# Last stages shared between three engines, first two orders spread on chip, and the second layer's centre loads issued from ScalarE's queue

**Profiler page.** The page is one execution under the profiler, slowest core; times in us unless marked ns, Lnnn a source line. Parts: engine busy times, 40 slices in busy tenths (PEclk is TensorE's granted clock), DMA queues, the critical chain, the costliest instruction groups (busy, mean ns, idle before and its releaser), DMA issues. The chain is left out here.

```text
span 1426.0 us, 112351 instructions
## 1 busy us (share of the span) xinstructions
PE 1133.5 (79%) x51039; PEld 821.1 (58%) x51050; DVE 1030.5 (72%) x2629; ACT 720.3 (51%) x1417; POOL 749.5 (53%) x619
## 2 busy tenths in 40 slices
PE   3410397999999999679689999999999995164998
PEld 3300134676666766523478888888888883052443
DVE  7999596999999999868456666666666664845341
ACT  5620034666666666423467777777777772022330
POOL 4020014999999999411457777777676760010120
PEclk9755699999999999979799999999999997556999
DMA  7410462223222232266355555555555554002001
GB/s 224 152 30 4 104 144 52 72 73 77 70 72 72 74 76 60 50 150 129 79 127 144 142 143 143 144 144 141 145 144 145 137 136 91 0 3 60 1 1 30
DMA packets 95845, 135.03 MB, mean 95 GB/s; under 512 B 19741, under 2 KB 88953, under 8 KB 95737
## 3 DMA queue, kind: packets, MB, share of 16 engines
q1 hardware_dynamic: 83160, 109.70, 31.2%
q10 hardware_dynamic: 10048, 13.06, 4.3%
q0 software_dynamic: 2528, 11.01, 2.3%
HBM read 42.67 MB, written 4.26 MB: 33 GB/s over the span
## 5 line engine op out<-in xcount | busy, mean ns | idle before, releaser
L987 POOL TENSOR_TENSOR probs<-exps,point_inv 128x480 f32<-128x480 f32 x352 | 358.8, 1040 | 172.1 <-DVE point_inv L1238 162.2
L933 POOL TENSOR_TENSOR shared<-sorted_rows,centre 128x960 f16<-128x960 f32 x170 | 322.5, 1897 | 0.3
L1011 ACT ACTIVATE room<-ps_mapped 128x512 f32<-128x512 f32 x352 | 205.8, 595 | 77.2 <-PE ps_mapped L1124 77.1
L1156 PE MATMUL outs<-probsT,room 128*32 128x30 f32 x16896 | 227.2, 198 | 11.5 <-issue 10.5
L1018 ACT ACTIVATE probsT<-ps_probsT 128x512 f32<-128x512 f32 x352 | 189.7, 589 | 64.0 <-PE ps_probsT L1134 63.8
L1156 PEld LDWEIGHTS outs<-probsT,room 128*32 128x32 f32 x16896 | 196.8, 110 | 36.4 <-issue 28.9
L1134 PE MATMUL ps_probsT<-ident,probs 128*128 128x128 f32 x1408 | 191.3, 279 | 28.5 <-issue 25.7
L1225 DVE TENSOR_REDUCE row_max<-scores 128x32 f32<-128x320 f32 x176 | 84.6, 480 | 170.2 <-PE scores L1102 170.2
L1102 PE MATMUL scores<-by_head,apart_points 128*30 128x40 f16 x16896 | 184.3, 186 | 13.5 <-issue 7.4
L1102 PEld LDWEIGHTS scores<-by_head,apart_points 128*30 128x30 f16 x16896 | 161.6, 92 | 40.6 <-ACT apart_points L1049 18.9
L1134 PEld LDWEIGHTS ps_probsT<-ident,probs 128*128 128x128 f32 x1408 | 152.9, 142 | 41.1 <-issue 31.9
(11 more groups left out here) (327 smaller groups left out, 1401.2 us busy)
## 6 DMA issues: line engine op xcount, KB each, us to landing
by_head<-shared SPq DMA_DIRECT2D x704, 60.0 KB, 4.9
twice<-shared SPq DMA_DIRECT2D x258, 120.0 KB
ordered<-orders_scratch SPq DMA_DIRECT2D x30, 512.0 KB, 8.5
twice<-shared ACTq DMA_DIRECT2D x94, 120.0 KB, 2.6
centre<-feats_scratch SPq DMA_DIRECT2D x64, 128.0 KB
sorted_rows<-in_L_ffn_down_wq POOLq DMA_DIRECT2D x4, 896.0 KB, 4.8
sorted_rows<-in_L_ffn_gate_wq POOLq DMA_DIRECT2D x4, 768.0 KB, 6.0
sorted_rows<-in_L_ffn_up_wq POOLq DMA_DIRECT2D x4, 768.0 KB, 5.2
```

Of the source, the lines that this page charges most:

```text
L933: ins = eng.tensor_tensor(vectors[:, n % VSLOTS].rearrange("p (s c j) -> p s c j", s=STRIPS, j=WIN), unit_rows(sorted_rows, n), unit_centr ...
L987: gp.tensor_tensor(probs[:, n % 2, groups, 0:BLK].rearrange("p b (q j) -> p b q j", q=TRI), exps[:, n % 2, groups].unsqueeze(2).broadcast_ ...
L1011: sc.activation(mapped[:, n % 2, k * PER_MAP:(k + 1) * PER_MAP, :], ps_mapped[k % 2][:].rearrange("p (b o) -> p b o", o=O), ACT.Copy).then ...
L1156: ins = mm(outs[slot][go * O + oh * C:go * O + (oh + 1) * C, gh * DATA + e * BLK:gh * DATA + (e + 1) * BLK], mapped[:, slot, strip * SUBS ...
```

**Timings so far.**

| what | value |
|---|---|
| PE busy / DVE busy / ACT busy / POOL busy, whole span | 1133.5 / 1030.5 / 720.3 / 749.5 us |
| sort and prepare | start to 154.3 us |
| gathering of layer 0, of layer 1 | 154.3 to 230.7, 616.9 to 688.1 us |
| window attention of layer 1, first to last reduction of a unit (88 units) | 715.8 to 1192.7 us |
| PE busy in 716 to 940 us and in 940 to 1180 us | 215.1 of 224 us, 232.6 of 240 us |
| end of layer 1, mixing, attention over the batch | 1193.9 to 1290.0 us |
| in 1194 to 1291 us: PE / DVE / ACT / POOL busy | 38.8 / 60.5 / 12.7 / 5.0 us |
| in 1194 to 1291 us: mean granted clock | 0.55 |
| feed-forward: normalisation and split, then matmuls | 1290.8 to 1310.7, then to the end at 1426.0 us |
| ScalarE, a copy of 128x512 f32 from PSUM; an exponential of 128x320 f32 | 0.595 us; 0.471 us |
| one issue of a centre load (128 KB), 64 in all | 0.682 us of the issuing queue |

**Reference program.**

```python
# x: (16, 32, 512); xattn, attn and ffn in turn, each on a layer-normed x
x = x + xattn(ctx_4096, layernorm(x), ...)
x = x + attn(layernorm(x))
x = x + ffn(layernorm(x), gate_wq, gate_scale, up_wq, ...)

def xattn(coords, feats, ...):
    inds_list = [windows(argsort(key)) for key in four_space_filling_keys(coords)]   # window of 10
    # layer 1 and 2: gather the neighbours of each point by the four orders, self-attention among the
    # 10 neighbours per head (16-bit inputs, f32 arithmetic), linear, 1x1 convolution
    h = lrelu(instance_norm(h, (2, 3))); feats1 = h1.max(-1); feats2 = h2.max(-1)
    f3 = concatenate([feats, feats1, feats2], axis=1)
    h3 = einsum('oc,bcn->bon', W_conv3, f3)
    return lrelu(instance_norm(h3, (2,)))

def attn(x):                    # q: (L, B, C): for each position, attention over the 16 of the batch
    q = transpose(x, (2, 0, 1))
    prob = softmax(einsum('lnc,lmc->lnm', q, q) / sqrt(c))
    return x + transpose(einsum('lnm,lmc->lnc', prob, q), (1, 2, 0))

def ffn(x, ...):                # dequantised weights, 512 -> 1792 -> 512
    return down(silu(gate(x)) * up(x))
```

**Change tried.** It does six things. (1) At the end of the sort, the orders of batches 0 and 1 are spread over the 128 partitions by one matmul each (a one-hot row against the orders) and copied from PSUM by ScalarE and VectorE, so that both layers begin with two orders on chip; of the other orders the first is awaited alone before the next is issued; TensorE waits for a quarter of the one-hot matrix, not the whole. Some fills by GpSimd come ahead of the first weight load. (2) In layer 1 the loads of the next pair's centre are issued from ScalarE's queue. (3) The loads for the last block of layer 1 are issued during its last units, and the mean's matmul no longer waits for them. (4) In that block ScalarE does the normalisations (as scale and bias), GpSimd the residual addition, VectorE the bending and statistics; the queries are shared by ScalarE (7 batches) and VectorE (9), and VectorE makes the first stage tile. (5) The mask matmul of the small attention has bf16 operands. (6) The normalisation ahead of the feed-forward is shared by VectorE and ScalarE, and the split's copies are reordered.

```diff
-                if n == 2:
+                if n == 0:
...
+            act.wait_ge(ident_ready, 1)
+            nc.scalar.activation(one_hot[:], g["ident"][0:ROWS, 0:ROWS], ACT.Copy).then_inc(one_hot_ready, 1)
+            for b in range(2):
+                for m in range(2):
+                    act.wait_ge(spread_ready, METHODS * b + m + 1)
+                    nc.scalar.activation(g["first_orders"][:, b, m], turned[m][:].rearrange("p c n -> p (c n)"), ACT.Copy)\
+                        .then_inc(on_scalar, 1)
...
+            pe.wait_ge(one_hot_ready, 1)
+            pe.wait_ge(order_ready, 1)
+            pe.wait_ge(middle_ready, RT)
+            for b in range(2):
+                for m in range(METHODS):
+                    if b:
+                        pe.wait_ge(on_scalar if m < 2 else on_vector, m % 2 + 1)
+                    row = one_hot[:, m * B + b:m * B + b + 1].broadcast_to([ROWS, P])
+                    mm(turned[m][:].rearrange("p c n -> p (c n)"), row, order[:], start=True, stop=True).then_inc(spread_ready, 1)
...
+            for b in range(2):
+                for m in range(2, METHODS):
+                    dve.wait_ge(spread_ready, METHODS * b + m + 1)
+                    vec.tensor_copy(g["first_orders"][:, b, m], turned[m][:].rearrange("p c n -> p (c n)")).then_inc(on_vector, 1)
...
-        early = 2 if layer == 1 else 0
+        early = 2
...
+                if b == early:
+                    sp.wait_ge(order_in[b], 16)
...
-                pe.wait_ge(hot_ready, 4 * (b + 1))
                 for c in range(4):
+                    pe.wait_ge(hot_ready, 4 * b + c + 1)
...
+def load_tail(engine, g, sorted_rows):
+
+    first, w_mix, x_rows = tail_tiles(sorted_rows)
+    for copy in range(2):
+        engine.dma_start(w_mix[:, :, copy, :], g["w_mix"].rearrange("o (k f) -> o k f", k=2)).then_inc(g["w_mix_in"], 16)
+    for t in range(RT):
+        some = g["feats"][0:64, t * BPT:(t + 1) * BPT, :]
+        for half in range(2):
+            engine.dma_start(first[64 * half:64 * half + 64, t * BPT:(t + 1) * BPT, :],
+                             some[:, :, half * STRIP:(half + 1) * STRIP]).then_inc(g["first_in"], 16)
+    for quarter in range(4):
+        engine.dma_start(x_rows[quarter * C:(quarter + 1) * C],
+                         g["x"][:, :, quarter * P:(quarter + 1) * P].rearrange("b c l -> c b l")).then_inc(g["x_in"], 16)
...
+        def load_next_centre(engine, n):
+
+            pair, u = divmod(n, UNITS)
+            if pair + 1 < PAIRS and u % 2 == 0 and u < 2 * HEADS:
+                if pair >= 2 and u == 0:
+                    engine.wait_ge(centre_in_ready, UNITS * (pair - 1))
+                load_centre(engine, g, layer, centres[(pair + 1) % CSLOTS], pair + 1, u // 2,
+                            centre_loaded[(pair + 1) % CSLOTS])
...
-                if pair + 1 < PAIRS and u % 2 == 0 and u < 2 * HEADS:
-                    if pair >= 2 and u == 0:
-                        sp.wait_ge(centre_in_ready, UNITS * (pair - 1))
-                    load_centre(sp, g, layer, centres[(pair + 1) % CSLOTS], pair + 1, u // 2,
-                                centre_loaded[(pair + 1) % CSLOTS])
+                if TURNED:
+                    load_next_centre(sp, n)
+            if layer == 1:
+                sp.wait_ge(vectors_ready, NUNITS)
+                load_tail(sp, g, sorted_rows)
...
                     double_heads(n + 2)
+                load_next_centre(act, n)
...
+            nc.gpsimd.tensor_copy(one_hot[:], g["ident"][:])
+            nc.gpsimd.tensor_copy(mask[:], g["apart"][:]).then_inc(mask_ready, 1)
+            pool.wait_ge(g["x_in"], 64)
+            for t in range(FOUR):
+                pool.wait_ge(x_bent, t + 1)
+                nc.gpsimd.tensor_tensor(of_four(x1, t), of_four(x_rows, t), of_four(x1, t), ALU.add).then_inc(x_added, 1)
+            pool.wait_ge(queries_ready, 2)
...
+            pe.wait_ge(aggregated, 1)
+            mm(of_batches[0], g["average"][layer][:], strip_stats[:, :, :, 0], start=True, stop=True).then_inc(mean_done, 1)
+            pe.wait_ge(g["w_mix_in"], 32)
             for kind in range(2):
                 nc.tensor.transpose(misc[:, kind * C:(kind + 1) * C], w_mix[:, kind].rearrange("o d f -> o (d f)"),
                                     g["ident"][0:C, 0:C])
             mm(misc[:, P:2 * P], g["average"][0][:], g["average"][1][:], start=True, stop=True).then_inc(w_turned, 1)
-            pe.wait_ge(aggregated, 1)
-            mm(of_batches[0], g["average"][layer][:], strip_stats[:, :, :, 0], start=True, stop=True).then_inc(mean_done, 1)
             pe.wait_ge(spread_ready, 1)
             mm(of_batches[1], g["average"][layer][:], strip_stats[:, :, :, 1], start=True, stop=True).then_inc(var_done, 1)
             pe.wait_ge(w_ready, 1)
+            pe.wait_ge(g["first_in"], 32 * FOUR)
...
-                    mm(banks[:, quarter, 0:ITS * 32], g["ident"][:], g["apart"][:], start=True, stop=False,
+                    mm(banks[:, quarter, 0:ITS * 32], one_hot[:], mask[:], start=True, stop=False,
...
+            act.wait_ge(shift_ready, 1)
+            for pair in range(PAIRS):
+                for gh in range(GH):
+                    ins = sc.activation(hmax[:, pair, gh], hmax[:, pair, gh], ACT.Identity,
+                                        bias=away_scaled[:, pair, gh:gh + 1], scale=rstd[:, pair, gh:gh + 1])
+                ins.then_inc(normed_ready, 1)
             q_newton.on_scalar(act, eps_ready, 2, 2)
+            mixed = products[:].rearrange("p t (b l) -> p (t b) l", b=4)
+            act.wait_ge(q_ready, 1)
+            for t in range(FOUR):
+                for b in range(4 * t, 4 * t + 4):
+                    ins = sc.activation(x1[:, b, :], mixed[:, b, :], ACT.Identity, bias=q_away[:, 0, b:b + 1],
+                                        scale=q_rstd[:, b:b + 1])
+                ins.then_inc(fused_ready, 1)
             q_newton.on_scalar(act, eps_ready, 3, 3)
+            act.wait_ge(q_ready, 2)
+            for b in range(ON_VECTOR, B):
+                ins = sc.activation(queries[:, b, :], x1[:, b, :], ACT.Identity, bias=q_away[:, 1, b:b + 1],
+                                    scale=q_rstd[:, b:b + 1])
+            ins.then_inc(queries_ready, 1)
...
+            def bend_mixed(t):
+                dve.wait_ge(fused_ready, t + 1)
+                vec.scalar_tensor_tensor(of_four(x1, t), of_four(x1, t), 0.2, of_four(x1, t), ALU.mult, ALU.max)\
+                    .then_inc(x_bent, 1)
+
+            bend_mixed(0)
             for t in range(FOUR):
-                for b in range(4 * t, 4 * t + 4):
-                    ins = vec.tensor_scalar(x1[:, b, :], mixed[:, b, :], q_mean[:, b:b + 1], q_rstd[:, b:b + 1],
-                                            ALU.subtract, ALU.mult)
-                ins.then_inc(fused_ready, 1)
-            dve.wait_ge(x_in, 64)
-            for t in range(FOUR):
-                dve.wait_ge(fused_ready, t + 1)
-                link(vec.scalar_tensor_tensor(of_four(x1, t), of_four(x1, t), 0.2, of_four(x1, t), ALU.mult, ALU.max))
-                link(vec.tensor_tensor(of_four(x1, t), of_four(x_rows, t), of_four(x1, t), ALU.add))
+                if t + 1 < FOUR:
+                    bend_mixed(t + 1)
+                dve.wait_ge(x_added, t + 1)
                 ins = take_stats(x1, t)
             join_quarters(1, ins)
-            for b in range(B):
+            for b in range(ON_VECTOR):
                 ins = vec.tensor_scalar(queries[:, b, :], x1[:, b, :], q_mean[:, b:b + 1], q_rstd[:, b:b + 1],
                                         ALU.subtract, ALU.mult)
             ins.then_inc(queries_ready, 1)
+            dve.wait_ge(queries_ready, 2)
+            whole = queries[:]
+            vec.tensor_copy(stage[:, 0], bass.AP(whole.tensor, whole.offset, [whole.ap[0], [1, SPAN], [QL, B]]))\
+                .then_inc(first_stage_ready, 1)
...
+            def normalise(t):
+                for b in range(4 * t, 4 * t + 4):
+                    ins = nc.scalar.activation(normed[:, b, :], x2_quarters[:, b, :], ACT.Identity,
+                                               bias=away_scaled[:, b:b + 1], scale=rstd[:, b:b + 1])
+                ins.then_inc(odd_normed, 1)
+
+            def high_part(t):
                 act.wait_ge(turned_ready, t + 1)
                 nc.scalar.activation(tokens(normedT[:, 0, :, t * P:(t + 1) * P]), turned_tile(t), ACT.Copy)\
                     .then_inc(normed_high, 1)
+
+            def middle_part(t):
                 act.wait_ge(normed_left, t + 1)
                 nc.scalar.activation(normedT[:, 1, :, t * P:(t + 1) * P], normed_rest[:, t], ACT.Copy)\
                     .then_inc(normed_middle, 1)
+
+            act.wait_ge(away_ready, 1)
+            normalise(1)
+            normalise(3)
+            high_part(0)
+            for t in range(1, RT):
+                high_part(t)
+                middle_part(t - 1)
```

(63 more changed lines are left out.)

1 line of the change is left out of this document (removed).

**Estimate beforehand.** From 1194 to 1291 us no engine is full and the chain of serial stages sets the time; 24 us there, plus 3 in layer 0's gathering, minus 1 for centre loads, make 26 us less: 1406 us, range 1398 to 1416.

**After the run.** New time over old: 0.9909, so faster.

The changed kernel takes 1418.96 us (median of 4 runs, 1418.3 to 1420.31) against 1431.86 us before: a ratio of 0.9909, 95% interval 0.9893 to 0.9925. That is 12.9 us less, where 26 us were forecast. They are cut at the first fills of GpSimd in each block, the first aggregation of the last layer-1 block and the first statistics of the feed-forward.

A forecast was written before the change was run, and what follows sets the result against it.

The forecast's parts named there:

- 21 to 22 us: Last block of layer 1: mean 5, pairs 3, mixed rows 6, queries 2, mask 5 to 6 us saved.
- the mask's 5 to 6 us: Small attention over the batch: f32 mask matmuls, 2.05 us on the chain in each of four steps, quartered by bf16.
- a loss of 1 us: Layer 1's window attention: 28 centre-load issues of 0.68 us move to ScalarE, which has idle time; 1 us lost.
- 3 us had been counted: Layer 0's gathering: first one-hot no longer waits 7.34 us; after about 1.7 us sort cost, 3 us net gained.
- 5 us for the mean: Start of layer 1's last block: VectorE's 5.79 us idle behind late loads falls to a 0.70 us hand-over, saving 5 us.
- the third order, awaited alone, still limits: Both gatherings: the third order remains the limit despite two early orders; 3 us net in layer 0, nothing in layer 1.
- the eight pairs: Last block of layer 1: normalising, 0.73 us of VectorE 8 times, runs on ScalarE beside the bending; 3 us saved.
- the mixed rows: Mixed normalisation to second mean: of VectorE's 15.7 us, 5.2 go to ScalarE and four additions to GpSimd; about 6 us saved.
- For the queries 2 us: Last block of layer 1: sharing the queries' 4.19 us between ScalarE and VectorE saves 2 us.
- ahead of the feed-forward: Normalisation before the feed-forward: sharing its 4.19 us, with the split following sooner, saves 3 us.
- The opposite side named in the prediction: Centre loads on ScalarE delay units 0.68 us each, 19 us; orders 5 us late twice; about 1434 us; slower: 0.01.

**Why the forecast had the sign and missed the size.**

The forecast was 26 us less, to 1406 us; 12.9 us less were measured, to 1418.96 us. The main cause is two waits that the change itself brought in and the forecast left out or priced at nothing: large loads that starve TensorE of its own instructions at the end of layer 1's window attention (7.1 us), and a loading queue that stands still for one order before it sends the next (4.1 us in layer 1, 3.0 us in layer 0). With both taken out of the changed kernel it took 1402.07 us, 0.9800 of the kernel before, where the changed one took 0.9909.

That this is near the forecast 1406 us is in part luck, and the forecast terms did not come one by one. The last block of layer 1 was to gain 21 to 22 us and gained 13.0, mostly for want of the mask's 5 to 6 us. Against that stood two gains beyond the forecast: 4.3 us in the window attention of layer 1, where a loss of 1 us had been counted, and, once the wait for the third order was gone, 5.7 us in the gathering of layer 0 (70.67 us for 76.35), less 1.0 to 1.4 us in the sort, where 3 us had been counted.

1. **The early loads were counted as free.** The prediction took 5 us for the mean that no longer waits for loads, and that came: the idle time went from 5.79 to 0.70 us. But the 3 MB of features and x (12 loads of 256 KB) now travel while TensorE leaves its loop (43 rounds of two units) for the straight code of the last two units, which it has to read by DMA itself. It paused for nothing the profile shows for 3.42 and 5.10 us, at a DMA share of 0.99, and VectorE waited 12.76 us instead of 5.63. With the large loads in the next block again (and the small weights still early) the pauses at the same places were 0.75 and 2.16 us, the wait 6.09 us, the window attention 502.0 instead of 509.9 us, and the time 1414.82 us. The packets with TensorE's instructions started 2.3 and 2.6 us later in its stream with the loads under way. The step that failed is the 5 us for the mean: the sum has no term for what the loads cost where they went.

2. **The wait for the third order was seen and priced at zero.** The prediction said 3 us net gained in layer 0's gathering and nothing in layer 1's. Layer 0 gained 2.7 us less 1.0 us in the sort, and layer 1 lost 4.1 us. With this wait alone taken out the two gatherings took 70.67 and 70.90 us instead of 73.64 and 75.30. The third order was used no sooner for travelling alone (in layer 0 8.2 us after the start of the block, and 8.3 without the wait), while the fourth was used in layer 1 after 16.4 us instead of 11.9. Over the changed kernel and those made from it the two gatherings took 73.6 to 75.5 us with this wait, and 68.4 to 70.9 us without. The step that failed is "the third order, awaited alone, still limits", with nothing counted in layer 1: it was the fourth that limited. The 7.4 us of these stages are the shown part; the medians fell by about 11.7 us, and what the other 4 us are stays open.

3. **The bf16 mask was taken for a gain in each of four steps.** 5 to 6 us were forecast, from 2.05 us a step. The mask did shrink to 0.63 us, but from the first read of scores to the end of the last result the changed kernel needed 38.3 us against 37.9 before. About 1.3 us came ahead of the first read (it was that much later with the mask in f32 again), and nothing behind it. The step that failed is that the mask's time is on the chain in each step. TensorE's matmuls of 32x32 come in runs of 127 or 128, with a pause of 1.3 to 2.6 us between two runs, and a microsecond saved inside a run is waited out at its end. Half as many weighing matmuls of twice the width, so fewer instructions for as many columns, took 9.3 us off the block (74.6 us for 83.9), and the pauses over 0.6 us fell from 12.1 to 2.7 us in all. With the mask in f32 again the block took 3.6 us more and the kernel 1421.23 us, so the operand type is not without worth in the changed kernel; why the same f32 steps cost less in the kernel before is put down to where the pauses fall. One lay just behind the first weighing there, after 409 matmuls of the steps; with f32 in the changed kernel it came after 400, inside the weighing, and took 1.88 us. That reading rests on rows, and no run moved a pause by itself.

4. **Sharing the normalisations was right in kind, and its terms were too large.** For the eight pairs 3 us were forecast and 1.2 us came (10.0 to 8.8 us): ScalarE needs 7.97 us for 16 operations of 128x256, 0.98 us a pair, so it paces the loop in which VectorE's two steps had needed 1.25 us a pair. For the mixed rows 6 us were forecast and 4.9 came (15.7 to 10.9 us). For the queries 2 us were forecast; with the first stage tile and the first mask 3.0 us came (9.7 to 6.7 us), of which about 1.3 us are the mask's; ahead of the feed-forward 2.3 us of 3 (27.5 to 25.2 us).

5. **The centre loads were counted as 1 us lost, and are 4.3 us won.** The prediction looked at ScalarE, which would carry them, and not at SyncE, which they left. Before, the longer units of the loop took 5.7 to 5.85 us where SyncE issued a centre load and 5.5 us where not, as in the last 11 units, which have none; 66 units took 362.4 us, and 358.1 us after. With these loads alone back on SyncE they took 362.7 us, and the kernel 1423.37 us. This gain hid part of the two losses. The opposite side named in the prediction, a delay of 0.68 us by each issue on ScalarE, did not come.

The Trainium skill, page "Runtime: NRT & Kernel Launch", section "Instruction fetch mechanics", says that instructions are refilled in 16 KiB blocks of 256 over the sequencer's own DMA queue, that crossing a block is mostly hidden, and that a taken branch out of the two-page window forces a fetch. The size agrees with the trace: 128 matmuls with 128 weight loads between pauses, and 4 instruction packets of 0.07 MB in 16 us. That the crossing is mostly hidden does not hold for this stream of short matmuls, where most cost 1.3 to 2.6 us. On the branch no run here decides.

**What to carry to other kernels.**

Loads moved into idle time are free only if nothing in that time reads by DMA, and TensorE in unrolled code does: keep large transfers away from the place where it leaves a loop. Where short matmuls come with "issue" pauses at a fixed count, cut the number of instructions before their cost. When a duty moves from one queue to another, price what the old queue's next item gains as well as what the new one's loses, and never make a queue wait for one transfer before it issues the next without a reason from the trace.

**What the runs showed of the hardware.**

The pauses of TensorE fall with its instruction traffic. The DMA view of the changed kernel from 1246 to 1262 us, in 40 slices of 0.4 us (mean DMA share in tenths, GB/s, and the queues):

```profile
DMA  0020000000000100000000010000000010000000
GB/s 0 0 41 0 0 0 0 0 0 0 0 0 0 41 0 0 0 0 0 0 20 0 0 41 0 0 0 0 0 0 0 0 41 0 0 0 0 0 0 0
q8 instruction: 4, 0.07, 1.8%
```

Apart from these four packets only one moved in these 16 us, 0.01 MB on another instruction queue (q14, the 20 GB/s at 1254.0 us). The four on q8 start at 1246.84, 1251.24, 1255.57 and 1259.11 us, and TensorE's pauses end at 1253.69, 1257.90 and 1261.46 us, 2.3 to 2.5 us after the last three. That q8 carries TensorE's instructions is read from this match, and from its silence between 721.07 and 1181.71 us, while TensorE repeats the loop of the window attention. So a block of instructions takes about 2.4 us from the start of its transfer to use with the DMA engines idle. In the loaded stretch at the end of the window attention it took 2.6 and 2.7 us, but there the transfers started late, and pauses of up to 5.10 us were seen.

A long wait did not bring the next block in ahead of time. TensorE stood for VectorE for 5.20 us up to 1277.96 us, the next packet started at 1278.91 us, and 109 matmuls later TensorE paused for 2.54 us. Ahead of the first pause 400 matmuls went by without one (from 1242.20 to 1251.67 us). Two packets started in that time, at 1243.19 and 1246.84 us, while TensorE stood for VectorE for 0.47 and 1.33 us; that these waits covered the transfers is argued from the times, not shown by a run.
